# Graph attention scores: relu of the unmasked scores first, then one subtract-and-maximum against a mask built on two engines

## The chip, the cores and the metric

The kernel runs on one core of a Trainium2 chip. The core has five engines with queues of their own: TensorE (PE; its weight loads are shown as PEld), VectorE (DVE), ScalarE (ACT), GpSimd (POOL) and SyncE (SP, which here only issues DMA). They run side by side and wait for each other through semaphores. The metric is the device time of one execution in microseconds (us).

## The reference, cut to what matters

Inputs are x (2048 x 256), a dense 0/1 adjacency (2048 x 2048, float32), and the weights of a graph attention layer and of a mixture of eight experts. The change lies in the attention layer:

```python
Wh1 = h @ W[:IN_C]; Wh2 = h @ W[IN_C:]          # h is the layer norm of x
s1 = Wh1 @ a_w;     s2 = Wh2 @ a_w
e = s1[:, None] + s2[None, :] + a_b
e = jnp.where(e >= 0, e, ALPHA * e)             # ALPHA = 0.2
e = jnp.where(adj > 0, e, -9e15)
att = softmax(e, axis=1)
x = x + att @ (h @ fc_w + fc_b)
# then: layer norm, top-2 gate over 8 experts, two-layer FFN, weighted sum, added to x
```

## The kernel before

The program writes out every engine's instruction order by hand; nothing is scheduled for it. In time it goes through: layer norm and transposes of x; s2 as a row that is the same on all partitions (`s2_rows`, 128 x 2048); the values h @ fc_w + fc_b (`value`, 16 blocks); attention over 16 row tiles of 128 rows; a second layer norm and routing; the experts, tile by tile. All that comes after attention waits for its end.

A row tile t is 128 rows by 2048 columns. Its scores go through four engines:

- SP loads the adjacency rows into one of two buffers (`adj_sb`, parity of t), as soon as the score pass of t - 2 has freed it (line 333); a weight load follows each.
- DVE, `mask` (line 861): adjacency to 0 or -9e15, whole row, in place.
- DVE, `spread_s2` (line 871): z = mask + s2, with the row's maximum, one pass of 128 x 2048. In the trace it is CUSTOM_DVE_ANT_0, followed by a short read of the accumulator.
- ACT, `relu_row` (line 541) and `relu` (line 547, two halves): 4 x relu(z + what s1 gives), which with z makes the leaky relu.
- POOL, `leaky`: the row's maximum and its negation (lines 425, 428), and z + relu in two halves (line 433, 128 x 1024 each); `total` (line 419) adds up the row's sum of exponents.
- ACT, `exponent` (line 557), two halves, with the sum of each.
- PE, `turn` (line 1243): 16 transposes in four quarters q, to PSUM. ACT, `round_turned` (line 521): the rounded high part, and DVE, `rest_turned` (line 876): the remainder. PE, `attend` (line 1255): 12 products per quarter.
- DVE, `finish_rows` (lines 882, 885) and `statistics` (line 825) when a tile is done.

The order within one iteration t of the attention loop, before the change:

- PE: for q in 0 to 3: attend(t, q), turn(t+1, q).
- ACT: exponent(t+1, half 0), round_turned(t, 2), relu_row and relu(t+2, half 0), round_turned(t, 3), exponent(t+1, half 1), round_turned(t+1, 0), relu(t+2, half 1), round_turned(t+1, 1).
- DVE: rest_turned(t, 2), finish_rows(t-1), mask(t+3), statistics(t-1), rest_turned(t, 3), rest_turned(t+1, 0), spread_s2(t+3), rest_turned(t+1, 1).
- POOL: total(t-2), leaky(t), tile after tile.

Ahead of the loop comes a prologue in which the scores of tiles 0 to 2 are made between the evictions of the values: for each value block ACT does `round_value`, DVE does `rest_value` (lines 916, 918), and PE's block t waits for rest_value of block t - 4.

Of the kernel before, what the change touches and what calls it, by code (L numbers as in the profile page):

```python
# [23 lines left out]
P = 128  # L24
SLOPE = 0.2
MASKED = -9000000000000000.0
# [6 lines left out]
def graph_attention_experts(nc, x, adj, gnn_w, a_w, a_b, fc_w, fc_b, gate_w, gate_b, w1, b1, w2, b2, out):  # L33
# [24 lines left out]
    HOTS = 8  # L58

    WARM_START, WARM_SPLIT, WARM_NORM, WARM_CHOICE, WARM_RANK, WARM_GATHER = 42, 4, 6, 20, 33, 24  # L60
    CONSTS = 11
# [3 lines left out]
    with ctx:  # L65
# [27 lines left out]
        z_max = sb("z_max", [P, 2])  # L93
        relu_max = sb("relu_max", [P, 2])
        e_max = sb("e_max", [P, 2])
        neg_max = sb("neg_max", [P, 2])
        half_sums = sb("half_sums", [P, T, 2])
# [34 lines left out]
        relu_part = at("relu_part", LOW + 56 * K, [P, N])  # L132
# [128 lines left out]
        mask_ready = sem("mask_ready"); z_ready = sem("z_ready"); relu_ready = sem("relu_ready")  # L261
        e_max_ready = sem("e_max_ready"); e_ready = sem("e_ready"); probs_ready = sem("probs_ready")
# [10 lines left out]
        neg_max_ready = sem("neg_max_ready"); b2_zero = sem("b2_zero"); b2_hi = sem("b2_hi"); b2_lo = sem("b2_lo")  # L273
        b2_selected = sem("b2_selected")
        tables = sem("tables"); experts_known = sem("experts_known"); one_rows = sem("one_rows")
        pool_passed = sem("pool_passed")
# [32 lines left out]
        def _(sp):  # L309
# [35 lines left out]
            sp.wait_ge(e_ready, 2 * T)  # L345
# [12 lines left out]
        def _(pool):  # L358
# [28 lines left out]
            pool.memset(minus_one[:, :], -1.0).then_inc(consts, 1)  # L387
            pool.memset(cum_blocks[:, 0:1], 0.0).then_inc(consts, 1)
# [1070 lines left out]
```

## Time and profile before

| | |
|---|---|
| median of 3 runs | 494.41 us (493.51 to 495.2) |
| span of the profiled execution | 494.0 us |
| PE busy | 464.6 us (94%) |
| DVE busy | 371.9 us (75%) |
| ACT busy | 321.4 us (65%) |
| POOL busy | 273.9 us (55%) |

Busy shares are averages over stages with different limits, so a change in one stage is read from that stage's windows and timelines. In a timeline each row has the start, the duration, the engine, the line of the kernel, the operation, the tiles written and read, and their shapes; "idle" is the time in which the engine stood before it, with what released it. Instructions of the same kind in a row are merged (x2). An engine's next instruction often starts a little before the recorded end of the one before; the time from start to start is what an instruction costs its queue. Spans on POOL are rough, and an instruction that was issued but could not proceed counts as busy.

### The profile page before, as it was taken

The page shows a single profiled execution, that of the slowest core. Times are in us where ns is not written, and L with a number is a line of the kernel's source. Part 1 is how long each engine was busy: PE and PEld are TensorE (multiplying, and loading weights), DVE is VectorE, ACT ScalarE, POOL GpSimd, SP SyncE. Part 2 cuts the span into 40 slices and gives each one's busy share as a digit, 9 for nine tenths or more (in the row PEclk, how much of TensorE's full clock was granted, in tenths as well). Part 3 has the DMA queues.
Part 4 walks back from the last instruction along what each step waited for, and adds up shares of the span by engine and source line. Part 5 has one row for each costly group of instructions (what it writes and reads, how often), then busy time and mean ns, then how long its engine had stood idle before and what let it go on. Part 6 is the DMA issues. An engine that isn't in the chain of part 4 may idle for free.

```text
span 494.0 us, 11124 instructions
## 1 busy us (share of the span) xinstructions
PE 464.6 (94%) x3633; PEld 437.5 (89%) x3633; DVE 371.9 (75%) x644; ACT 321.4 (65%) x582; POOL 273.9 (55%) x246
## 2 busy tenths in 40 slices
PE   7699999999999999986999999999999999999991
PEld 7588899989898994976999999999999999999981
DVE  5968799999998773882787787887877777556670
ACT  1557788888888865011776666666666666679980
POOL 2308699999999800177235555555555544456222
PEclk9989999999999999998999999999999999999997
DMA  7406345463639009962112222212222222231100
GB/s 257 164 5 251 129 158 226 148 234 139 243 135 332 1 29 324 349 195 75 33 17 46 43 38 42 41 34 42 42 42 40 42 32 34 33 44 30 16 3 2
DMA packets 28402, 50.53 MB, mean 102 GB/s; under 512 B 3618, under 2 KB 23028, under 8 KB 26324
## 3 DMA queue, kind: packets, MB, share of 16 engines
q1 hardware_dynamic: 20884, 40.83, 23.5%
q0 software_dynamic: 7488, 9.32, 11.3%
q8 instruction: 17, 0.28, 0.2%
q14 instruction: 13, 0.11, 0.1%
HBM read 41.74 MB, written 9.31 MB: 103 GB/s over the span
## 4 chain that ended last, share of the span: by engine, by line
PE 49%; DMA 1%; DVE 1%; issue 1%; POOLq 0%; ACT 0%; POOL 0%; DVEq 0%; ACTq 0%
PE bank L1409 22%; PE bank L1371 18%; PE bank L1388 5%; PE bank L1354 2%; PE bank L1414 2%; DMA out<-y_sb,add_now 1%; DMA x_rows<-xn_dram,gather_now 1%; POOLq L65 0%; DVE h_lo L1127 0%; DVE w_lo L1102 0%; DVE w_lo L1082 0%; DVE h_hi L1125 0%; ACT w_hi L521 0%; POOL x_rows L470 0%; ACT y_sb L731 0%
## 5 line engine op out<-in xcount | busy, mean ns | idle before, releaser
L486 POOL DMA_INDIRECT out<-y_sb,add_now x39 | 71.2, 1827 | 108.9 <-ACT y_sb L731 89.4
L433 POOL TENSOR_TENSOR z<-z,relu_part 128x1024 f32<-128x1024 f32 x32 | 106.5, 3348 | 2.8 <-ACT relu_part L547 2.5
L721 ACT ACTIVATE h_full<-bank,b_cols 128x256 f32<-128x256 f32 (+1 forms) x184 | 69.5, 444 | 50.4 <-DVE h_lo L1127 48.2
L521 ACT ACTIVATE w_hi<-w_sb 128x1024 fp32r x76 | 78.1, 1058 | 15.4 <-PE bank L1371 13.7
L1409 PE MATMUL bank<-w_hi,h_hi 128*128 128x256 f32 x304 | 86.6, 285 | 0.9 <-DVE w_lo L1102 0.9
L1409 PE MATMUL bank<-w_lo,h_hi 128*128 128x256 f32 x304 | 86.0, 283 | 0.0
L1409 PE MATMUL bank<-w_hi,h_lo 128*128 128x256 f32 x304 | 85.9, 283 | 0.0
L1255 PE MATMUL bank<-v_hi,pt_hi 128*128 128x256 f32 x256 | 77.9, 304 | 4.5 <-DVE pt_lo L876 2.7
L1371 PE MATMUL bank<-xt_hi,w_hi 128*128 128x256 f32 x256 | 74.6, 291 | 0.0
L1371 PE MATMUL bank<-xt_hi,w_lo 128*128 128x256 f32 x256 | 73.1, 286 | 0.0
L1371 PE MATMUL bank<-xt_lo,w_hi 128*128 128x256 f32 x256 | 73.1, 285 | 0.0
L1255 PE MATMUL bank<-v_hi,pt_lo 128*128 128x256 f32 x256 | 72.4, 283 | 0.0
L1255 PE MATMUL bank<-v_lo,pt_hi 128*128 128x256 f32 x256 | 72.3, 282 | 0.0
L1102 DVE TENSOR_TENSOR w_lo<-w_sb,w_hi 128x1024 fp32r<-128x1024 f32 x44 | 52.0, 1223 | 22.4 <-ACT w_hi L521 22.3
L1409 PEld LDWEIGHTS bank<-w_hi,h_hi 128*128 128x128 f32 x304 | 58.3, 192 | 1.1 <-issue 1.1
L1409 PEld LDWEIGHTS bank<-w_lo,h_hi 128*128 128x128 f32 x304 | 58.3, 192 | 0.0
L1409 PEld LDWEIGHTS bank<-w_hi,h_lo 128*128 128x128 f32 x304 | 58.3, 192 | 0.0
L1255 PEld LDWEIGHTS bank<-v_hi,pt_hi 128*128 128x128 f32 x256 | 48.8, 191 | 10.0 <-DVE pt_lo L876 8.6
L1125 DVE CAST h_hi<-h_full 128x512 fp32r<-128x512 f32 x78 | 34.4, 441 | 30.6 <-PE bank L1409 26.5
L470 POOL DMA_INDIRECT x_rows<-xn_dram,gather_now x39 | 43.5, 1114 | 24.0 <-issue 14.4
L1127 DVE TENSOR_TENSOR h_lo<-h_full,h_hi 128x512 fp32r<-128x512 f32 x78 | 54.3, 696 | 2.7
L1371 PEld LDWEIGHTS bank<-xt_hi,w_hi 128*128 128x128 f32 x256 | 49.8, 195 | 0.2 <-ACT h_full L721 0.2
(197 smaller groups left out, 1072.1 us busy)
## 6 DMA issues: line engine op xcount, KB each, us to landing
adj_sb<-adj SPq DMA_DIRECT2D x16, 1024.0 KB, 4.8
w_sb<-L_ffn_W SPq DMA_DIRECT2D x16, 512.0 KB, 5.6
w_sb<-L_ffn_W SPq DMA_DIRECT2D x8, 1024.0 KB, 11.9
x_sb<-x SPq DMA_DIRECT2D x4, 512.0 KB, 5.3
out<-x_sb SPq DMA_DIRECT2D x4, 512.0 KB, 6.5
xn_dram<-xn SPq DMA_DIRECT2D x4, 512.0 KB, 5.3
x_rows<-xn_dram,gather_now POOLq DMA_INDIRECT x39, 2.9
out<-y_sb,add_now POOLq DMA_INDIRECT x39, 3.9
```

The costliest lines, as they stand in the source:

```text
L433: pool.tensor_tensor(z[:, par, cols], z[:, par, cols], relu_part[:, cols], ALU.add)\
L470: pool.indirect_dma_start(out=x_rows[:, par, h, :], out_offset=None, in_=xn2_dram, in_offset=bass.IndirectOffsetOnAxis(ap=gather_now[:, pa ...
L486: pool.indirect_dma_start(out=out, out_offset=bass.IndirectOffsetOnAxis(ap=add_now[:, par, h:h + 1], axis=0), in_=y_sb[:, par, h, :], in_o ...
L521: return act.activation(dst, src, ACT.Copy)
L721: act.activation(h_full[:, b % 2, i * n:(i + 1) * n], h_bank[k][:, i * n:(i + 1) * n], ACT.Relu, bias=b1_cols[:, bass.ds(e * FB + m * b + ...
L1102: vec.tensor_tensor(lo[:, rows, :].unsqueeze(1), w2_sb[:, bass.ds(e, 1), rows, :], hi[:, rows, :].bitcast(F32).unsqueeze(1), ALU.subtract) ...
L1125: vec.tensor_copy(hi, full).then_inc(h_hi_ready, 1)
L1127: vec.tensor_tensor(h_lo[:, blocks, cols], full, hi.bitcast(F32), ALU.subtract)\
L1255: mm = pe.matmul(attn_bank[par][:, 0:D], left[:, q, cols], right[:, block_j, :], start=(block_j == 0 and n == 0), stop=(block_j == T - 1 a ...
L1371: mm = pe.matmul(h_bank[b][:, i * TILE:(i + 1) * TILE], left[:, d, cols], right[:, par, d, :], start=(n == 0), stop=(n == len(passes) - 1))
L1388: mm = pe.matmul(h_bank[k][:, i * P:(i + 1) * P], w1_full[:, d, cols], xt_full[:, par, d, 0:P], start=(d == 0), stop=(d == DB - 1))
L1409: mm = pe.matmul(y[:, 0:D], left[:, fb, rows], right[:, fb, :], start=(fb == 0 and right is hi and left is h_hi), stop=False)
```

## The change

The leaky relu is taken before the mask. All scores are scaled down by 2^-53, so that the mask is a plain 0 or 1, which stands for -2^53, about -9e15, after scaling back. With a = "no edge" (0 or 1):

- ACT: z = relu(s2 and s1) straight from `s2_rows`, in two halves, for tile t+3 (it was t+2), with no input from DVE. relu_row is gone.
- DVE, `mask`: left half only, a - s2 in one pass with two inputs. It stands at tile t+2 (it was t+3).
- POOL, `mask_right`: right half, in two passes (compare, then subtract s2).
- DVE, `score`: z = z - (a - s2) with the row's maximum, one pass of 2048, for tile t+2 (it was t+3). It waits for both halves of the mask and both of the relu.
- POOL, `negate`: the maximum scaled back and negated, one small pass. POOL's order is mask_right(t+2), total(t), negate(t+2). Its adds are gone.
- ACT, `exponent`: scales back as it reads; it waits for the negation.
- The buffer `relu_part` is gone; the prologue's order is rewritten to match; both first masks now wait for s2.

```diff
-MASKED = -9000000000000000.0
+SHRINK = 2.0 ** -53
...
+            pool.memset(unscale[:, :], -1.0 / SHRINK).then_inc(consts, 1)
...
-            def leaky(t, par):
-
-                pool.wait_ge(relu_ready, 3 * t + 1)
-                pool.tensor_tensor(e_max[:, par:par + 1], z_max[:, par:par + 1],
-                                   relu_max[:, par:par + 1], ALU.add).then_inc(e_max_ready, 1)
-                pool.wait_ge(e_max_ready, t + 1)
-                pool.tensor_tensor(neg_max[:, par:par + 1], e_max[:, par:par + 1], minus_one[:, :], ALU.mult)\
+            def mask_right(t, par, turn):
+
+                pool.wait_ge(adj_in[par], 16 * turn + 16)
+                pool.sem_inc(pool_passed, 1)
+                pool.tensor_scalar(adj_sb[:, par, HALVES:], adj_sb[:, par, HALVES:], 0.0, None, ALU.is_le)\
+                    .then_inc(no_edge_right, 1)
+                pool.wait_ge(no_edge_right, t + 1)
+                pool.tensor_tensor(adj_sb[:, par, HALVES:], adj_sb[:, par, HALVES:], s2_rows[:, HALVES:], ALU.subtract)\
+                    .then_inc(mask_ready_right, 1)
+
+            def negate(t, par):
+
+                pool.wait_ge(z_ready, t + 1)
+                pool.tensor_tensor(neg_max[:, par:par + 1], top_scaled[:, par:par + 1], unscale[:, :], ALU.mult)\
                     .then_inc(neg_max_ready, 1)
-                for half in range(2):
-                    cols = slice(half * N // 2, (half + 1) * N // 2)
-                    pool.wait_ge(relu_ready, 3 * t + 2 + half)
-                    pool.tensor_tensor(z[:, par, cols], z[:, par, cols], relu_part[:, cols], ALU.add)\
-                        .then_inc(e_ready, 1)
-
-            leaky(0, 0)
-            leaky(1, 1)
-            with pool.Fori(1, T // 2) as k:
+
+            pool.wait_ge(s2_ready, QUADS)
+            for t in range(2):
+                mask_right(t, t, 0)
+            for t in range(2):
+                negate(t, t)
+            with pool.Fori(0, T // 2 - 1) as k:
                 for par in range(2):
-                    total(2 * k + par - 2)
-                    leaky(2 * k + par, par)
+                    mask_right(2 * k + par + 2, par, k + 1)
+                    total(2 * k + par)
+                    negate(2 * k + par + 2, par)
...
             def relu(t, par, half):
 
                 cols = slice(half * N // 2, (half + 1) * N // 2)
-                act.activation(relu_part[:, cols], z[:, par, cols], ACT.Relu, scale=(1 - SLOPE) / SLOPE,
+                if not isinstance(t, int) or t > 1:
+                    act.wait_ge(probs_ready, 2 * t + half - 3)
+                    act.sem_inc(act_passed, 1)
+                act.activation(z[:, par, cols], s2_rows[:, cols], ACT.Relu, scale=(1 - SLOPE) / SLOPE,
                                bias=s1_pos[:, bass.ds(t, 1)]).then_inc(relu_ready, 1)
...
             def exponent(t, par, half):
                 cols = slice(half * N // 2, (half + 1) * N // 2)
-                act.wait_ge(e_ready, 2 * t + half + 1)
                 if half == 0:
                     act.wait_ge(neg_max_ready, t + 1)
...
-                act.activation(probs[:, par, cols], z[:, par, cols], ACT.Exp, bias=neg_max[:, par:par + 1],
+                act.activation(probs[:, par, cols], z[:, par, cols], ACT.Exp, bias=neg_max[:, par:par + 1], scale=1 / SHRINK,
...
-                ahead = not static or t + 2 < T
+                ahead = not static or t + 3 < T
...
-                    relu_row(t + 2, par)
-                    relu(t + 2, par, 0)
+                    relu(t + 3, 1 - par, 0)
...
-                    relu(t + 2, par, 1)
+                    relu(t + 3, 1 - par, 1)
...
             def mask(t, par, turn):
 
                 vec.wait_ge(adj_in[par], 16 * turn + 16)
-                vec.tensor_scalar(adj_sb[:, par, :], adj_sb[:, par, :], 0.0, MASKED, ALU.is_le, ALU.mult)\
-                    .then_inc(mask_ready, 1)
+                vec.scalar_tensor_tensor(adj_sb[:, par, 0:HALVES], adj_sb[:, par, 0:HALVES], 0.0, s2_rows[:, 0:HALVES],
+                                         ALU.is_le, ALU.subtract).then_inc(mask_ready, 1)
 
             def masked(t):
+
                 vec.wait_ge(mask_ready, t + 1)
-                if not isinstance(t, int) or t > 1:
-                    vec.wait_ge(probs_ready, 2 * t - 2)
-
-            def spread_s2(t, par):
-
-                vec.tensor_tensor_reduce(z[:, par, :], adj_sb[:, par, :], s2_rows[:, :], 1.0, -3.0e38,
-                                         ALU.add, ALU.max, z_max[:, par:par + 1]).then_inc(z_ready, 1)
+                vec.wait_ge(mask_ready_right, t + 1)
+                vec.wait_ge(relu_ready, 2 * t + 2)
+
+            def score(t, par):
+
+                vec.tensor_tensor_reduce(z[:, par, :], z[:, par, :], adj_sb[:, par, :], 1.0, -3.0e38,
+                                         ALU.subtract, ALU.max, top_scaled[:, par:par + 1]).then_inc(z_ready, 1)
...
-                ahead = not static or t + 3 < T
+                ahead = not static or t + 2 < T
                 if here:
                     rest_turned(t, 2)
                 if not static or t > 0:
                     finish_rows(t - 1, 1 - par)
                 if ahead:
-                    mask(t + 3, 1 - par, half + (3 + par) // 2)
-                    masked(t + 3)
+                    mask(t + 2, par, half + 1)
                 if not static or t > 0:
                     vec.wait_ge(x1_ready, t)
                     statistics(t - 1)
                 if here:
                     rest_turned(t, 3)
+                if ahead:
+                    masked(t + 2)
                 if following:
                     rest_turned(t + 1, 0)
                 if ahead:
-                    spread_s2(t + 3, 1 - par)
+                    score(t + 2, par)
                 if following:
                     rest_turned(t + 1, 1)
...
-            for t in range(2):
-                mask(t, t, 0)
...
             vec.wait_ge(s2_ready, QUADS)
+            for t in range(2):
+                mask(t, t, 0)
+            for t in range(0, 3):
+                rest_value(t)
             masked(0)
-            spread_s2(0, 0)
-            for t in range(0, 4):
+            rest_value(3)
+            score(0, 0)
+            for t in range(4, 6):
                 rest_value(t)
-            spread_s2(1, 1)
-            for t in range(4, 8):
+            masked(1)
+            rest_value(6)
+            score(1, 1)
+            for t in range(7, 13):
                 rest_value(t)
...
```

## Rows read from the trace of the kernel before

**Rows 1.** The page's first part: busy time and share of the span, instructions.

```profile
PE 464.6 (94%) x3633; PEld 437.5 (89%) x3633; DVE 371.9 (75%) x644; ACT 321.4 (65%) x582; POOL 273.9 (55%) x246
```

**Rows 2.** Timeline of PE, where attention and its last tile begin, where it ends.

```profile
55.05 0.39 PE L1255 MATMUL bank<-v_hi,pt_hi 128*128 128x256 f32 x1 [1.06 <-DVE v_lo L918]
...
176.75 0.36 PE L1255 MATMUL bank<-v_hi,pt_hi 128*128 128x256 f32 x1
...
182.59 0.60 PE L1188 MATMUL bank<-ident,xn 128*128 128x128 f32 x4
```

**Rows 3.** Windows: length, busy PE, PEld, DVE, ACT, POOL; granted clock, DMA share, GB/s.

```profile
80.00:100.00 20.00, 19.35 (x157) 18.16 (x156) 18.14 (x25) 16.45 (x27) 19.79 (x13) 1.00 0.55 196
```

**Rows 4.** Timeline of PE, the transposes of two successive quarters where nothing waits.

```profile
62.20 0.60 PE L1243 MATMUL bank<-ident,probs 128*128 128x128 f32 x4
...
64.08 0.60 PE L1243 MATMUL bank<-ident,probs 128*128 128x128 f32 x4
```

**Rows 5.** Timeline of POOL, one tile of the loop.

```profile
75.23 6.79 POOL L433 TENSOR_TENSOR z<-z,relu_part 128x1024 f32<-128x1024 f32 x2
82.00 1.17 POOL L419 TENSOR_TENSOR row_sum<-half_sums  x1
...
83.57 2.40 POOL L433 TENSOR_TENSOR z<-z,relu_part 128x1024 f32<-128x1024 f32 x1
```

**Rows 6.** Timelines of DVE and POOL in the prologue.

```profile
29.14 2.35 DVE L861 TENSOR_SCALAR adj_sb<-adj_sb 128x2048 f32<-128x2048 f32 x2
...
33.49 2.29 DVE L871 CUSTOM_DVE_ANT_0 z<-adj_sb,s_rows 128x2048 f32<-128x2048 f32 x1 [1.36 <-ACT s_rows L601]
...
37.37 6.79 POOL L433 TENSOR_TENSOR z<-z,relu_part 128x1024 f32<-128x1024 f32 x2 [0.52 <-ACT relu_part L547]
...
38.52 3.39 DVE L871 CUSTOM_DVE_ANT_0 z<-adj_sb,s_rows 128x2048 f32<-128x2048 f32 x1
...
39.72 4.43 POOL L433 TENSOR_TENSOR z<-z,relu_part 128x1024 f32<-128x1024 f32 x1
...
44.12 1.17 POOL L425 TENSOR_TENSOR e_max<-z_max,relu_max 128x1 f32<-128x1 f32 x1
45.37 0.19 POOL L428 TENSOR_TENSOR neg_max<-e_max,minus_one 128x1 f32<-128x1 f32 x1
```

**Rows 7.** Timeline of DVE, the same tile of the loop as rows 5.

```profile
76.84 2.93 DVE L871 CUSTOM_DVE_ANT_0 z<-adj_sb,s_rows 128x2048 f32<-128x2048 f32 x1
...
79.70 1.28 DVE L876 TENSOR_TENSOR pt_lo<-bank,pt_hi 128x512 fp32r<-128x512 f32 x2
80.90 0.15 DVE L882 RECIPROCAL row_rcp<-row_sum  x1
...
81.67 1.45 DVE L861 TENSOR_SCALAR adj_sb<-adj_sb 128x2048 f32<-128x2048 f32 x1
83.60 0.43 DVE L825 BATCH_NORM_STATS2 stats<-x_sb  x1 [0.48 <-ACT probs L557]
83.95 0.67 DVE L876 TENSOR_TENSOR pt_lo<-bank,pt_hi 128x512 fp32r<-128x512 f32 x1
```

**Rows 8.** Groups by line and shape, POOL's casts, DVE's two-input pass: busy, mean ns | idle.

```profile
L403 POOL CAST fc_hi<-fc_ext 128x516 fp32r<-128x516 f32 x1 | 0.7, 662 | 4.1 <-DVE c_cols L840 4.1
...
L397 POOL CAST fcb_parts<-fcb_raw 33x256 fp32r<-33x256 f32 x1 | 0.4, 393 | 10.6 <-DMA fcb_raw<-L_gnn_fc_b 10.6
...
L1102 DVE TENSOR_TENSOR w_lo<-w_sb,w_hi 128x1024 fp32r<-128x1024 f32 x44 | 52.0, 1223 | 22.4 <-ACT w_hi L521 22.3
```

**Rows 9.** Timeline of ACT in the loop: exponent, rounding, relu.

```profile
82.22 1.15 ACT L557 ACTIVATE probs<-z,neg_max 128x1024 f32<-128x1024 f32 x1 [0.50 <-POOL z L433]
...
83.37 0.57 ACT L521 ACTIVATE pt_hi<-bank 128x512 fp32r<-128x512 f32 x1
83.85 1.14 ACT L547 ACTIVATE relu_part<-z,s_pos 128x1024 f32<-128x1024 f32 x1
```

**Rows 10.** The page's DMA issues: the adjacency loads, KB each, median us to landing.

```profile
adj_sb<-adj SPq DMA_DIRECT2D x16, 1024.0 KB, 4.8
```

More of the change, by code:

```diff
@@ L58, in graph_attention_experts @@
     HOTS = 8
+    HALVES = N // 2
     WARM_START, WARM_SPLIT, WARM_NORM, WARM_CHOICE, WARM_RANK, WARM_GATHER = 42, 4, 6, 20, 33, 24
-    CONSTS = 11
+    CONSTS = 12
     assert D == 256 and N == 2048 and FB == 8 and TE == P and SLOTS == 2 * FULL + HALF
@@ L92, in graph_attention_experts @@
         s1_pos = sb("s1_pos", [P, T])
-        z_max = sb("z_max", [P, 2])
-        relu_max = sb("relu_max", [P, 2])
-        e_max = sb("e_max", [P, 2])
+        top_scaled = sb("top_scaled", [P, 2])
         neg_max = sb("neg_max", [P, 2])
+        unscale = sb("unscale", [P, 1])
         half_sums = sb("half_sums", [P, T, 2])
@@ L600, in _ @@
                 act.wait_ge(s2_psum, c + 1)
-                act.activation(s2_rows[:, c * BANK:(c + 1) * BANK], wide_bank[c % 2][:, :], ACT.Copy, scale=SLOPE)\
+                act.activation(s2_rows[:, c * BANK:(c + 1) * BANK], wide_bank[c % 2][:, :], ACT.Copy, scale=SLOPE * SHRINK)\
                     .then_inc(s2_ready, 1)
@@ L607, in round_value @@
                 copy(v_hi[:, t, :], value_bank[t % 4][:, 0:D]).then_inc(v_hi_ready, 1)
-            for t in range(0, 2):
-                round_value(t)
+            round_value(0)
+            act.wait_ge(s2_ready, QUADS)
             act.wait_ge(s1_ready, 1)
-            relu_row(0, 0)
             relu(0, 0, 0)
+            round_value(1)
+            relu(0, 0, 1)
             for t in range(2, 4):
                 round_value(t)
-            relu(0, 0, 1)
-            for t in range(4, 8):
+            act.wait_ge(s1_ready, 2)
+            relu(1, 1, 0)
+            round_value(4)
+            relu(1, 1, 1)
+            for t in range(5, 7):
                 round_value(t)
             exponent(0, 0, 0)
-            act.wait_ge(s1_ready, 2)
-            relu_row(1, 1)
-            relu(1, 1, 0)
-            for t in range(8, 10):
+            for t in range(7, 9):
                 round_value(t)
             exponent(0, 0, 1)
-            for t in range(10, 12):
+            act.wait_ge(s1_ready, 3)
+            for t in range(9, 11):
                 round_value(t)
-            relu(1, 1, 1)
+            relu(2, 0, 0)
+            round_value(11)
+            relu(2, 0, 1)
             round_value(12)
@@ L915, in rest_value @@
                 vec.wait_ge(v_hi_ready, t + 1)
[L916 removed]
+                vec.tensor_scalar(s1_pos[:, t:t + 1], value_bank[t % 4][:, D:D + 1], ab_col[:, :], (1 - SLOPE) * SHRINK,
                                   ALU.add, ALU.mult).then_inc(s1_ready, 1)
@@ L927, in _ @@
             vec.wait_ge(s2_ready, QUADS)
+            for t in range(2):
+                mask(t, t, 0)
+            for t in range(0, 3):
+                rest_value(t)
             masked(0)
-            spread_s2(0, 0)
-            for t in range(0, 4):
+            rest_value(3)
+            score(0, 0)
+            for t in range(4, 6):
                 rest_value(t)
-            spread_s2(1, 1)
-            for t in range(4, 8):
+            masked(1)
+            rest_value(6)
+            score(1, 1)
+            for t in range(7, 13):
                 rest_value(t)
-            mask(2, 0, 1)
-            for t in range(8, 12):
-                rest_value(t)
-            masked(2)
-            spread_s2(2, 0)
-            rest_value(12)
             rest_turned(0, 0)
```

15 lines of the change are left out of this document (4 added, 11 removed).

## The prediction

> **What bounds the kernel now.** I read the page's busy shares first, then its slices, then stage windows, then one loop iteration on each engine. TensorE (PE) is busy 94% of the span [rows 1], but the change touches only the attention stage, from PE's first attention product at 55.05 to the first transpose of the next stage at 182.59, 127.5 us [rows 2]. There a window of 20 us shows something else: POOL busy 19.79, PE 19.35, DVE 18.14, ACT 16.45, with the clock granted in full, 1.00, the 2.4 GHz level [rows 3]. Where nothing holds PE, its transposes of successive quarters follow each other by 1.87 us, so that a row tile of four quarters costs 7.49 [rows 4]. The loop runs slower: one tile's POOL adds start at 75.23 and the next tile's at 83.57, 8.34 later [rows 5]. So each looped tile costs PE about 0.85 us of waiting, and POOL, without idle time, sets the pace.
>
> Why POOL needs 8.3 us for two adds is seen by laying its rows beside DVE's. An add alone takes 2.35: the first of the prologue ran from 37.37 to the second's start at 39.72 [rows 6]. The pair in the loop takes 6.79 [rows 5]. DVE's score pass (line 871) takes 2.29 alone (at 33.49, before POOL had work), but 3.39 when it was issued at 38.52 inside that first add: it stood until 39.72 and then ran its 2.2 [rows 6]. The second add, issued at 39.72, took 4.43, about 2.1 more than alone: it stood while the score ran. So the two are exclusive by whole instructions. In the loop, 2 x 2.33 of adds plus 2.13 of score in their midst give the 6.79; then row_sum stands 1.17 behind the mask [rows 5, 7].
>
> **The change part by part.**
>
> *POOL's adds.* Two adds per tile leave, and the small e_max add. In comes, per tile, a compare of half a row (128x1024, one input) and a subtract of it (two inputs); row_sum and the negation stay. The subtract is the add's twin: 2.35. The compare has no row. The nearest one-input POOL row is a cast, 128x516 in 0.66, against 33x256 in 0.39: 1.04 ns per element, so 1.19 at 1024. The far end is a two-input pass, 2.35; the other end, half the cast's slope, 0.65. I take 1.19, since a cast is the nearest in kind [rows 8]. The Trainium skill (GPSIMD Engine Reference, Engine selection) calls one-input work roughly line rate; at 1.2 GHz that is an estimate of 0.9, and the sum below would be some 4 us lower. Its section Performance pitfalls for Q7 kernels has loops that produce a truth value at 2.03 cycles per element before unrolling; an estimate of 1.9 with the fixed part, and some 9 us more. No row of this kernel shows either.
>
> *DVE's mask.* A whole row with one input (2.35 for two in the prologue, 1.45 in the loop [rows 6, 7]) becomes half a row with two inputs. A two-input 128x1024 pass takes 1.22 [rows 8], 1.15 up to the next instruction. So half the width saves DVE nothing. Bounds: 1.07 (half of the score's 2.13) and 1.3.
>
> *DVE's score* stays one two-input pass of 2048. The adds no longer hold it up, so 2.93 falls to 2.29, on an engine that doesn't set the pace.
>
> *ACT* loses the small relu_max; relu (1.14) and exponent (1.15 to the next instruction) keep their sizes [rows 9]. Its new self-waits are for exponents two instructions back: nothing.
>
> *The order* is what costs. Now the score runs three tiles ahead: score(t+3) in iteration t, and exponent(t+1) finds its data ready. After the change score(t+2) runs in iteration t, and exponent(t+2) is the first thing of ACT's next iteration. Queued behind it on ACT is the rounding of quarter 2; DVE's remainder of that quarter waits for the rounding, and behind that remainder stand the finish, the next mask and the next score. POOL's queue has the same turn: the negation waits for the score, and the next tile's compare stands behind it although its adjacency has landed (the load is issued when the score before last has ended, and takes 4.8 us [rows 10]). That gives two rings, each closing once per tile.
>
> Ring A, through ACT: score 2.29, POOL's wake 0.08 (45.29 to 45.37), negation 0.19, ACT's wake 0.20 (adds end at 82.02, exponent at 82.22), exponent with its accumulator read 1.15, rounding 0.57, remainder 0.60, finish 0.77 (80.90 to 81.67), half mask 1.15, statistics 0.35, remainders 0.60 + 0.60: 8.55 [rows 5, 6, 7, 9].
>
> Ring B, through POOL: score 2.29, wake 0.08, negation 0.19, gap 0.08, compare 1.19, gap 0.08, subtract 2.35, which ends 6.26 after the score began. The mask comes up at 5.85 by ring A and, being exclusive with the subtract, starts only at 6.26; then mask 1.15, statistics 0.35, two remainders 1.20: 8.96. This is the longer ring, and is 7.77 + compare.
>
> That the half mask is exclusive with POOL is taken from the score, a two-input DVE pass. The Trainium skill (SBUF — State Buffer, Who interferes with whom) says it of every DVE instruction with two SBUF inputs against a POOL instruction that reads SBUF, and the score's rows agree.
>
> *Sum of the stage.* The first two tiles run at 7.49; from score(2) to score(15) there are 13 intervals at the ring's pace; the last tile, which turns nothing, takes 5.84 (176.75 to 182.59) [rows 2]: 14.98 + 13 x 8.96 + 5.84 = 137.3, against 127.5: +9.8. PE then stands some 1.5 us per tile; its 0.85 of today lie in a window granted 1.00, so I add nothing for the clock [rows 3].
>
> *Prologue.* Today both masks run before the scores' input is complete (29.14), score(0) starts at 33.49, score(1) at 38.52, and rest_value(4) follows it at 41.9 [rows 6]. After it, masks and POOL's four passes can only start at 33.4 and take turns: mask(0) to 34.6, compare to 35.8, mask(1) to 36.9, subtract to 39.3, compare to 40.5. If score(0) gets in then, rest_value(4) comes at 42.7, +0.8; if POOL's second subtract is first, at 45.0, +3.2. TensorE's value passes wait for it, so attention starts that much later. The two requests fall within 0.4 us of each other; I take +2.0.
>
> *Together:* +11.8 on the profiled 494.0, 505.8. The runs' median is 494.41, 0.4 above that span, and what lies around the span is untouched: 506.2.
>
> **The rivals.**
>
> *Dear compare.* If POOL's compare costs as much as a two-input pass, ring B is 10.12: +15.1 on the forecast's stage and 1.2 more in the prologue, 522.5; at a middle of 1.86, about 515. For it: POOL's two-input passes run at half the one-input rate already. Against: the cast row.
>
> *The mask doesn't stand behind the subtract* (it gets through, or the compare is under 0.8 and the subtract is over in time). Then ring A sets 8.55: 14.98 + 111.15 + 5.84 = 132.0, +4.5, with +0.8 in front: 499.7. For it: the two rings differ by 0.41 only.
>
> *Faster.* With POOL unloaded, PE's own 7.49 decides: 15 x 7.49 + 5.84 = 118.2, -9.3, with +0.8: 485.9. It needs ring A to close under the PE pace; to gain 0.3% at all it needs a ring under 8.03. Ring A would have to be 0.52 shorter than its rows, whose largest terms were each read undisturbed. The place would be the exponent: were quarter 2's rounding not behind it, ring A would lose 1.9. ACT's written order puts it there.
>
> *No change:* a ring between 8.03 and 8.3 with a cheap prologue, 494.
>
> **How the numbers follow.** Forecast 0.53, dear compare 0.22, unblocked mask 0.15, faster 0.06, no change 0.04. 0.3% (1.5 us) is about what a measurement of this kernel can tell from no change. Faster 0.06, same 0.05 (no change, and the low edge of the unblocked case), slower 0.89. The range runs from 498, the unblocked case with 1.7 us to spare, to 518, a compare of 2.1; left out are faster, no change and the dear compare's upper third, less than 0.2.
>
> **What would show it.** In the changed kernel's looped tiles: score starts 9.0 apart; POOL idle after row_sum until the score ends; a score pass near 2.29; a half mask lengthened by some 0.4, ending about 1.15 after the subtract does; ACT's exponent of half 0 waiting on POOL's negation; DVE waiting about 1.6 us on the rounding of quarter 2; PE waiting over 1 us per tile on the exponent or the remainder. Wrong would be: score starts under 8.0 apart, PE without waits, a compare far from 1.2, or exponents that don't wait on the negation.

## The result and the profile after

The changed kernel takes 527.3 us (median of 4, 526.84 to 528.52) against 494.41: a ratio of 1.0664, 95% interval 1.0639 to 1.0688. The direction was forecast, the size was not: +32.9 us where the forecast was +11.8, and the time lies 9 us above the range. The profiled execution has a span of 526.8, against 494.0. In two of the experiments below (no_compare, mask_all_on_dve) some executions ran in a slower state, at a mean clock of 0.963 to 0.965, and make the upper end of the ranges given there.

The page's first part for the changed kernel (busy time, share, instructions), to be laid beside [rows 1]:

```profile
PE 471.0 (89%) x3633; PEld 444.1 (84%) x3633; DVE 380.7 (72%) x644; ACT 316.4 (60%) x566; POOL 248.0 (47%) x231
```

POOL is busy 26 us less, as the adds have gone, and PE's share falls. Where the time came from is read from PE's timeline, first attention product and first transpose of the next stage, beside [rows 2]:

```profile
58.19 0.38 PE L1260 MATMUL bank<-v_hi,pt_hi 128*128 128x256 f32 x1 [1.06 <-DVE v_lo L924]
...
214.43 1.91 PE L1193 MATMUL bank<-ident,xn 128*128 128x128 f32 x16
```

Attention is 156.2 us instead of 127.5: +28.7. It begins 3.1 later, and what follows it takes 526.8 - 214.4 = 312.4 instead of 311.4. Together +32.8. A window of the stage (busy PE, PEld, DVE, ACT, POOL, granted clock, DMA share, GB/s), where [rows 3] had four engines near their limit:

```profile
80.00:100.00 20.00, 16.61 (x125) 15.98 (x124) 14.63 (x20) 12.18 (x20) 12.59 (x8) 0.91 0.41 146
```

No engine is full any more: this is a ring of waits. One tile of it on POOL, beside [rows 5]:

```profile
107.47 0.19 POOL L434 TENSOR_TENSOR neg_max<-top_scaled,unscale 128x1 f32<-128x1 f32 x1 [3.76 <-DVE top_scaled L876]
107.62 2.77 POOL L425 TENSOR_SCALAR adj_sb<-adj_sb 128x1024 f32<-128x1024 f32 x1
110.48 2.41 POOL L428 TENSOR_TENSOR adj_sb<-adj_sb,s_rows 128x1024 f32<-128x1024 f32 x1
112.84 1.18 POOL L418 TENSOR_TENSOR row_sum<-half_sums  x1
117.78 0.19 POOL L434 TENSOR_TENSOR neg_max<-top_scaled,unscale 128x1 f32<-128x1 f32 x1 [3.76 <-DVE top_scaled L876]
118.39 2.77 POOL L425 TENSOR_SCALAR adj_sb<-adj_sb 128x1024 f32<-128x1024 f32 x1 [0.42 <-issue]
```

and the same tile on DVE, beside [rows 7]:

```profile
105.11 2.28 DVE L876 CUSTOM_DVE_ANT_0 z<-z,adj_sb 128x2048 f32<-128x2048 f32 x1
...
109.63 0.69 DVE L881 TENSOR_TENSOR pt_lo<-bank,pt_hi 128x512 fp32r<-128x512 f32 x1 [1.63 <-ACT pt_hi L526]
...
111.01 2.96 DVE L865 SCALAR_TENSOR_TENSOR adj_sb<-adj_sb,s_rows 128x1024 f32<-128x1024 f32 x1
113.89 0.41 DVE L829 BATCH_NORM_STATS2 stats<-x_sb  x1
114.23 1.26 DVE L881 TENSOR_TENSOR pt_lo<-bank,pt_hi 128x512 fp32r<-128x512 f32 x2
115.42 2.27 DVE L876 CUSTOM_DVE_ANT_0 z<-z,adj_sb 128x2048 f32<-128x2048 f32 x1
```

Read from start to start, the ring closes like this: score and wake 2.36 (105.11 to 107.47), negation 0.15, **compare 2.86** (107.62 to 110.48), subtract 2.36 (to 112.84), then the mask, which was issued at 111.01 and stood until the subtract had ended, 1.05 (to 113.89), statistics 0.34, two remainders 1.19: score again at 115.42. That is 10.31. Every second tile in the middle of the loop adds 0.45: at 118.39 POOL stood 0.42 with no releaser but "issue"; POOL's loop handles two tiles per turn, and this is where it starts over. The scores of tiles 2 and 15 start at 63.43 and 198.69, so 13 intervals take 135.3, 10.40 each. In two of the 13 (masks at 79.67 and 184.22, 0.15 and 0.11 before the comparison's end) the mask got in ahead of the subtract and took 1.22; these intervals, 10.32 and 9.80, are shorter than others with a turn-over.

ACT in that tile shows the other end of the ring:

```profile
107.87 1.15 ACT L558 ACTIVATE probs<-z,neg_max 128x1024 f32<-128x1024 f32 x1 [4.37 <-POOL neg_max L434]
```

The groups by line and shape (busy, mean ns) give the prices over all tiles:

```profile
L425 POOL TENSOR_SCALAR adj_sb<-adj_sb 128x1024 f32<-128x1024 f32 x16 | 45.3, 2832 | 12.9 <-ACT s_rows L601 9.9 <-issue 2.9
...
L865 DVE SCALAR_TENSOR_TENSOR adj_sb<-adj_sb,s_rows 128x1024 f32<-128x1024 f32 x16 | 41.6, 2608 | 3.3 <-ACT s_rows L601 3.3
L428 POOL TENSOR_TENSOR adj_sb<-adj_sb,s_rows 128x1024 f32<-128x1024 f32 x16 | 40.2, 2515 | 1.3
...
L876 DVE CUSTOM_DVE_ANT_0 z<-z,adj_sb 128x2048 f32<-128x2048 f32 x16 | 36.5, 2283 | 0.0
```

The comparison of half a row costs more than the subtraction with two inputs. The prologue, DVE and POOL, beside [rows 6]:

```profile
32.60 3.20 DVE L865 SCALAR_TENSOR_TENSOR adj_sb<-adj_sb,s_rows 128x1024 f32<-128x1024 f32 x2 [3.28 <-ACT s_rows L601]
...
39.71 2.38 DVE L876 CUSTOM_DVE_ANT_0 z<-z,adj_sb 128x2048 f32<-128x2048 f32 x1
...
32.71 3.75 POOL L425 TENSOR_SCALAR adj_sb<-adj_sb 128x1024 f32<-128x1024 f32 x1 [9.92 <-ACT s_rows L601]
36.54 2.39 POOL L428 TENSOR_TENSOR adj_sb<-adj_sb,s_rows 128x1024 f32<-128x1024 f32 x1
38.90 2.77 POOL L425 TENSOR_SCALAR adj_sb<-adj_sb 128x1024 f32<-128x1024 f32 x1
41.76 2.55 POOL L428 TENSOR_TENSOR adj_sb<-adj_sb,s_rows 128x1024 f32<-128x1024 f32 x1
```

The first score ran at 39.71 in the midst of POOL's second comparison, and neither was held up by more than 0.1 (2.38 and 2.77). PE's timeline has three waits for value remainders there, where the kernel before has none ahead of attention's own:

```profile
38.08 0.39 PE L1236 MATMUL bank<-fc_hi,xn_t_hi 128*128 128x258 f32 x1 [0.30 <-DVE v_lo L924]
...
42.61 0.39 PE L1236 MATMUL bank<-fc_hi,xn_t_hi 128*128 128x258 f32 x1 [0.69 <-DVE v_lo L924]
...
47.67 0.39 PE L1236 MATMUL bank<-fc_hi,xn_t_hi 128*128 128x258 f32 x1 [1.33 <-DVE v_lo L924]
```

The first stands behind the masks, the second behind score 0, the third behind score 1, which could start only when POOL's second subtract had ended (44.27).

### The profile page after: what moved, and what is told of

Same layout as the page of the kernel before. It is cut to its first block and busy times, and to the rows that moved or that the text cites. A ratio compares the mean times of both kernels' runs of the same rounds, so it can differ in the third digit from the quotient of the medians.

```text
span 526.8 us, 11085 instructions
## 1 busy us (share of the span) xinstructions
PE 471.0 (89%) x3633; PEld 444.1 (84%) x3633; DVE 380.7 (72%) x644; ACT 316.4 (60%) x566; POOL 248.0 (47%) x231
## 5 line engine op out<-in xcount | busy, mean ns | idle before, releaser
L1260 PE MATMUL bank<-v_hi,pt_hi 128*128 128x256 f32 x256 | 80.0, 313 | 14.5 <-DVE pt_lo L881 13.4
L1260 PE MATMUL bank<-v_hi,pt_lo 128*128 128x256 f32 x256 | 74.5, 291 | 0.0
L1260 PE MATMUL bank<-v_lo,pt_hi 128*128 128x256 f32 x256 | 74.5, 291 | 0.0
L558 ACT ACTIVATE probs<-z,neg_max 128x1024 f32<-128x1024 f32 x32 | 36.7, 1147 | 58.6 <-POOL neg_max L434 58.4
L1107 DVE TENSOR_TENSOR w_lo<-w_sb,w_hi 128x1024 fp32r<-128x1024 f32 x44 | 51.9, 1222 | 23.8 <-ACT w_hi L526 23.7
L1260 PEld LDWEIGHTS bank<-v_hi,pt_hi 128*128 128x128 f32 x256 | 51.1, 200 | 17.4 <-DVE pt_lo L881 16.0
L881 DVE TENSOR_TENSOR pt_lo<-bank,pt_hi 128x512 fp32r<-128x512 f32 x64 | 42.5, 680 | 28.2 <-ACT pt_hi L526 25.2
L1130 DVE CAST h_hi<-h_full 128x512 fp32r<-128x512 f32 x78 | 33.9, 434 | 29.7 <-PE bank L1414 25.6
L475 POOL DMA_INDIRECT x_rows<-xn_dram,gather_now x39 | 42.0, 1078 | 24.3 <-issue 14.7
```

Source lines behind the costliest of these rows:

```text
L475: pool.indirect_dma_start(out=x_rows[:, par, h, :], out_offset=None, in_=xn2_dram, in_offset=bass.IndirectOffsetOnAxis(ap=gather_now[:, pa ...
L558: act.activation(probs[:, par, cols], z[:, par, cols], ACT.Exp, bias=neg_max[:, par:par + 1], scale=1 / SHRINK, accum_out=half_sums[:, bas ...
L881: vec.tensor_tensor(pt_lo[:, q, :], turn_bank[q][:, :], pt_hi[:, q, :].bitcast(F32), ALU.subtract)\
L1107: vec.tensor_tensor(lo[:, rows, :].unsqueeze(1), w2_sb[:, bass.ds(e, 1), rows, :], hi[:, rows, :].bitcast(F32).unsqueeze(1), ALU.subtract) ...
L1130: vec.tensor_copy(hi, full).then_inc(h_hi_ready, 1)
L1260: mm = pe.matmul(attn_bank[par][:, 0:D], left[:, q, cols], right[:, block_j, :], start=(block_j == 0 and n == 0), stop=(block_j == T - 1 a ...
```

## The experiments

Three questions were open after the traces: whether the comparison's price is all of the miss; whether it is the operation or the instruction that is dear; and what the 3.1 us ahead of the loop are. Each ratio is to the kernel before on the same chip. Times are medians.

**A copy in place of the comparison** (copy_for_compare).

```diff
-                pool.tensor_scalar(adj_sb[:, par, HALVES:], adj_sb[:, par, HALVES:], 0.0, None, ALU.is_le)\
+                pool.tensor_copy(adj_sb[:, par, HALVES:], adj_sb[:, par, HALVES:])\
```

> POOL's compare (2.77 us in the changed kernel) is replaced by a copy of the same half row onto itself; nothing else. The mask of the right half is then the raw adjacency, so the result is not the reference's. Theory 'price': the prediction's rings were right and only the compare was sized wrong. A one-input copy at the cast's slope takes 1.19; the ring through POOL closes in 7.77 + 1.19 = 8.96, the subtract still holds up the mask, and the time is the one predicted, 503 to 509. Rival 'elsewhere': the extra 21 us over the prediction come from the exponent's place on ACT, or from TensorE standing still and being granted a lower clock; then a cheaper compare leaves the time above 515.

508.74 us (507.71 to 510.29), ratio 1.0291 (1.0261 to 1.0321). The group of the pass:

```profile
L425 POOL COPY adj_sb<-adj_sb 128x1024 f32<-128x1024 f32 x16 | 17.6, 1100 | 12.3 <-ACT s_rows L601 8.4 <-issue 2.7 <-DMA adj_sb<-adj 1.3
```

1.10 us, close to the 1.19 that the prediction had taken from the casts, and the time is close to its 506.2, but in part by accident. The expected ring, with the mask held up by the subtract, is there in the middle of the loop only in every second tile; in the others the mask runs free:

```profile
106.39 1.22 DVE L865 SCALAR_TENSOR_TENSOR adj_sb<-adj_sb,s_rows 128x1024 f32<-128x1024 f32 x1
...
114.97 1.63 DVE L865 SCALAR_TENSOR_TENSOR adj_sb<-adj_sb,s_rows 128x1024 f32<-128x1024 f32 x1
```

Scores are 8.56 and 9.00 apart, where ring A alone gives 8.55 and POOL's turn-over, 0.39 here, comes in every second tile. The stage takes 135.2 (59.80 to 194.99), 21.0 less than in the changed kernel; but attention starts 1.6 later, with a granted clock of 0.74 from 40 to 60. So of the 32.9 us of loss 18.6 go with the comparison's price, net of what this clock takes back.

**The pass left out** (no_compare): the compare's three lines are removed.

> POOL's compare and the wait on it are left out; the subtract works on the raw adjacency, so the result is not the reference's. Price: the subtract is over at about 5.0 after the score began, before the mask comes up at 5.85, so the ring through ACT sets the pace, 8.55 per tile, and the prologue costs about 1: 498 to 502, still slower than before the change. Elsewhere: above 515. If the time falls below 494, the ring through ACT was overestimated.

503.29 us (499.99 to 508.15), ratio 1.0212 (1.0152 to 1.0271). Two scores in DVE's timeline:

```profile
103.12 2.28 DVE L873 CUSTOM_DVE_ANT_0 z<-z,adj_sb 128x2048 f32<-128x2048 f32 x1
...
111.69 2.28 DVE L873 CUSTOM_DVE_ANT_0 z<-z,adj_sb 128x2048 f32<-128x2048 f32 x1
```

8.57 apart: the prediction's ring A, 8.55 from rows of before alone. The median is above the expected 498 to 502; the profiled execution, 499.99, is the shortest of the four, and even it is longer than any of the kernel before on that chip (at most 494.89). So a comparison that costs nothing would have left the kernel slower by 1 to 2%: the order of the work costs by itself.

**Arithmetic in place of the comparison** (affine_for_compare): 1 - adjacency, the same result on 0/1 input.

```diff
-                pool.tensor_scalar(adj_sb[:, par, HALVES:], adj_sb[:, par, HALVES:], 0.0, None, ALU.is_le)\
+                pool.tensor_scalar(adj_sb[:, par, HALVES:], adj_sb[:, par, HALVES:], -1.0, 1.0, ALU.mult, ALU.add)\
```

> POOL's compare becomes adjacency times -1 plus 1, the same numbers by arithmetic, same instruction form with two operations. Price: if it is the comparison that is dear on POOL, this pass takes 1.2 to 1.6 and the time is 504 to 512; if it is the form of the instruction, it takes 2.7 or more and the time stays at 526 or above.

509.7 us (505.98 to 511.33), ratio 1.0292 (1.024 to 1.0344).

```profile
L425 POOL TENSOR_SCALAR adj_sb<-adj_sb 128x1024 f32<-128x1024 f32 x16 | 17.7, 1107 | 14.2 <-ACT s_rows L601 9.9 <-issue 2.8 <-DMA adj_sb<-adj 1.4
```

The same instruction on the same tile takes 1.11 with two arithmetic operations and 2.77 with one comparison. The operation is dear, not the form. (One arithmetic operation alone in that form was not run.)

**Rounding ahead of the exponent** (rounding_first), with the comparison left as it is; this opens ring A and lets the mask come before the subtract.

```diff
-                if following:
-                    exponent(t + 1, 1 - par, 0)
                 if here:
                     round_turned(t, 2)
+                if following:
+                    exponent(t + 1, 1 - par, 0)
```

> ACT rounds quarter 2 ahead of the exponent of half 0 (two lines exchanged); all work stays, the dear compare too. Price, with the rings as predicted: DVE's remainder, finish and mask no longer wait for the exponent; the mask comes up about 4.0 after the score began, before the subtract (5.5), and is over when the subtract starts. What is left behind the subtract is one remainder: 2.29 + 0.08 + 0.19 + 0.08 + 2.77 + 0.08 + 2.35 + 0.05 + 0.60 = 8.5 per tile instead of 10.5, 499 to 504. Rival 'POOL alone': the ring closes through compare, subtract, mask, statistics and two remainders whatever ACT does; then nothing changes, 525 to 529.

507.82 us (505.36 to 510.21), ratio 1.0287 (1.0253 to 1.032). POOL, then DVE, in one tile, with one more row of DVE from the tile before:

```profile
108.62 2.77 POOL L425 TENSOR_SCALAR adj_sb<-adj_sb 128x1024 f32<-128x1024 f32 x1 [0.42 <-issue]
111.47 2.40 POOL L428 TENSOR_TENSOR adj_sb<-adj_sb,s_rows 128x1024 f32<-128x1024 f32 x1
...
105.04 0.69 DVE L881 TENSOR_TENSOR pt_lo<-bank,pt_hi 128x512 fp32r<-128x512 f32 x1 [1.53 <-POOL adj_sb L428]
...
109.83 1.22 DVE L865 SCALAR_TENSOR_TENSOR adj_sb<-adj_sb,s_rows 128x1024 f32<-128x1024 f32 x1
...
114.19 0.69 DVE L881 TENSOR_TENSOR pt_lo<-bank,pt_hi 128x512 fp32r<-128x512 f32 x1 [1.97 <-ACT z L549]
```

The mask now runs in the midst of the comparison and takes 1.22: it no longer stands behind anything. That POOL's queue alone sets the pace (the rival) falls; the gain is 19.5 us with the dear comparison still there. The expected 499 to 504 was missed: scores are 8.70 and 9.16 apart instead of 8.5, by the loop's 0.42 every second tile and 0.3 between the subtract's end (113.87) and the next remainder. The profile puts that remainder's wait down to ACT's z, a relu of the tile after, for which it does not wait; in the tile before it names POOL's subtract.

**Both** (affine_rounding_first).

> Both edits that gained 18 to 20 us alone, together: the mask's right half by arithmetic (1.11 us on POOL) and ACT's rounding of quarter 2 ahead of the exponent. Theory 'exclusive': a DVE pass with two inputs and a POOL pass with two inputs exclude each other, a POOL pass with one input does not hold DVE up. Then the cheap pass lets the subtract start at 3.7 after the score, before the mask comes up at 4.0; the subtract ends at 6.2, and mask, statistics and two remainders follow: 8.9 per tile, 505 to 511, no better than either edit alone. Rival 'free': without exclusion the two gains add up, the ring falls under 8 and the time under 496.

507.75 us (504.79 to 509.88), ratio 1.0276 (1.0226 to 1.0326). The gains don't add up, and the time is in the expected range: with a short first pass the mask meets the subtract again (2.94 and 3.41 instead of 1.22), and scores are 8.57 and 9.02 apart.

**The half mask one tile earlier** (mask_one_ahead): as the last, and DVE makes mask(t+3) after score(t+2) and quarter 1's remainder.

> As the run before, and DVE's half mask is made one tile ahead, right behind score and remainder, so that it falls beside POOL's one-input pass and not behind the subtract. Exclusive: behind the subtract only one remainder is left, POOL's ring is 7.1; the ring through ACT (score 2.3, negation 0.5, exponent 1.15, relu 1.1, rounding 0.5, exponent 1.15, rounding 0.6, remainder 0.6) sets about 8.0: stage 125, 2.7 less than before the change, prologue 2 to 4 more: 492 to 498. Rival: if the mask's place is not what costs, 504 or more.

500.9 us (500.4 to 501.44), ratio 1.0138 (1.0119 to 1.0158). Scores 8.10 and 8.35 apart, attention 127.3 us, as in the kernel before; yet 500.9, above the expected 492 to 498, since attention starts at 61.08. The windows ahead of it:

```profile
40.00:45.00 5.00, 2.69 (x16) 2.06 (x15) 5.00 (x9) 2.93 (x7) 1.46 (x2) 1.00 0.08 10
45.00:55.00 10.00, 10.00 (x39) 8.43 (x39) 4.58 (x12) 4.99 (x9) 3.75 (x4) 0.50 0.76 311
```

PE stood for 2.3 of 5 us, and then the granted clock was 0.50, the 1.2 GHz level, for 10 us in which PE was the busy engine. The loss had moved out of the loop.

In the loop, POOL and DVE show a difference between the two one-input passes:

```profile
101.86 1.05 POOL L425 TENSOR_SCALAR adj_sb<-adj_sb 128x1024 f32<-128x1024 f32 x1
102.99 3.25 POOL L428 TENSOR_TENSOR adj_sb<-adj_sb,s_rows 128x1024 f32<-128x1024 f32 x1
...
102.15 1.83 DVE L865 SCALAR_TENSOR_TENSOR adj_sb<-adj_sb,s_rows 128x1024 f32<-128x1024 f32 x1
```

The mask, issued 0.29 after POOL's arithmetic pass, stood until that had ended (102.91) and ended 1.07 later; the subtract then stood behind the mask. The arithmetic pass excludes a two-input pass of DVE, where the comparison in rounding_first did not; the run before had been expected to show no hold by a pass with one input.

**Both relus last** (relu_last): as the last, with ACT's two relu halves behind the roundings of quarters 0 and 1, and POOL's first passes before s2 is there.

> As the run before, and ACT does both relu halves, which are wanted only a tile later, behind the roundings; and the two first inversions of the prologue run before s2 is there. The ring through ACT loses 1.1 and is 6.8, so TensorE's own 7.49 to 7.6 per tile sets the pace: stage about 119, 8.5 less than before the change, prologue 2 to 3 more: 487 to 491, faster than both kernels. Rival: if TensorE's standing was due to anything else than the rings, it stays above 494.

502.23 us (502.05 to 503.18), ratio 1.0168 (1.0149 to 1.0186): far from 487 to 491. Scores are 7.82 and 8.36 apart and attention takes 125.1 us (63.98 to 189.06), 2.4 less than before, where 8.5 less was expected: in the tiles that take 8.36 POOL's arithmetic stands behind the mask (111.99, 1.97 us), and the remainder and the score (116.76, 117.37) follow the subtract's end (116.40) as in rounding_first. And attention starts 8.9 late, behind these windows:

```profile
35.00:45.00 10.00, 6.72 (x23) 5.17 (x23) 8.02 (x15) 5.68 (x10) 2.15 (x2) 0.59 0.00 0
45.00:55.00 10.00, 10.00 (x35) 7.97 (x35) 5.04 (x13) 5.16 (x10) 3.75 (x4) 0.50 0.80 296
```

**The whole mask on DVE** (mask_all_on_dve): POOL's two passes are gone, ACT's order is that of relu_last.

```diff
-                vec.scalar_tensor_tensor(adj_sb[:, par, 0:HALVES], adj_sb[:, par, 0:HALVES], 0.0, s2_rows[:, 0:HALVES],
+                vec.scalar_tensor_tensor(adj_sb[:, par, :], adj_sb[:, par, :], 0.0, s2_rows[:, :],
                                          ALU.is_le, ALU.subtract).then_inc(mask_ready, 1)
```

> The whole mask as one two-input DVE pass of 2048 (2.21), POOL's two passes gone, ACT in the order of the run before, the mask in its old place. No exclusion is left. DVE's own work is 2.21 + 2.21 + 4 x 0.60 + 0.77 + 0.35 = 7.94 per tile, which sets the pace: stage 124, prologue 1 to 2 more: 491 to 495. Rival: if the half on POOL is worth its trouble, this is slower than the run before by 3 to 5 us.

492.46 us (489.96 to 499.03), ratio 0.9982 (0.9951 to 1.0014): no change that can be told. Mask and score fill DVE:

```profile
102.51 2.28 DVE L861 SCALAR_TENSOR_TENSOR adj_sb<-adj_sb,s_rows 128x2048 f32<-128x2048 f32 x1
106.23 2.28 DVE L871 CUSTOM_DVE_ANT_0 z<-z,adj_sb 128x2048 f32<-128x2048 f32 x1
110.42 2.28 DVE L861 SCALAR_TENSOR_TENSOR adj_sb<-adj_sb,s_rows 128x2048 f32<-128x2048 f32 x1
```

Tiles are 7.91 apart, which is DVE's own work; attention runs from 54.57 to 177.14, 122.6 us, with the clock at 1.00. Taking the relu first is no loss in itself, once ACT's order is changed too. Against relu_last, which has half of the mask on POOL and makes it a tile earlier, 9.8 us are gained, most of it ahead of attention, which relu_last starts 9.4 later, behind 0.50.

**The first two masks on DVE** (masks_first_on_dve): the changed kernel, but for tiles 0 and 1 DVE makes the whole mask and POOL none.

> The changed kernel with one edit ahead of the loop: the masks of tiles 0 and 1 are made whole by DVE, one pass of two inputs each, and POOL begins its halves with tile 2. The loop keeps the comparison on POOL. Theory (the prologue's loss comes from POOL's four passes in turn with the scores): attention's first product comes at about 54.6, where it stands in the kernel with the whole mask on DVE, 3.6 earlier than the 58.2 of the changed kernel; score starts in the loop stay 10.5 apart, and the time is 523 to 525. Rival (the loss in front is the rearranged order of ACT and DVE, whoever makes the masks): attention starts near 58 and the time stays at 526 to 529.

525.51 us (524.14 to 530.04), ratio 1.0666 (1.0624 to 1.0708): not to be told from the changed kernel's 1.0664. In the profiled execution the scores are still 10.3 and 10.6 apart, and attention runs from 55.58 to 211.48, 155.9 us. The windows from 40 to 60, first of the changed kernel, then of this one, then of rounding_first:

```profile
40.00:60.00 20.00, 16.92 (x94) 13.89 (x93) 12.02 (x31) 12.52 (x26) 9.84 (x7) 0.88 0.43 159
```

```profile
40.00:60.00 20.00, 18.33 (x123) 15.54 (x124) 14.31 (x34) 15.64 (x31) 5.72 (x5) 1.00 0.41 159
```

```profile
40.00:60.00 20.00, 16.95 (x116) 14.34 (x115) 13.13 (x33) 13.99 (x28) 8.87 (x7) 1.00 0.43 159
```

Attention's start of 55.58 looks like the theory's gain, but it isn't one: rounding_first has all four passes on POOL and starts attention at 55.62. The stretch is to be counted from DVE's first instruction that reads s2, since that comes at different times: before 33.49 to 55.05, 21.6 us; the changed kernel 32.60 to 58.19, 25.6; masks_first_on_dve 31.76 to 55.58, 23.8; rounding_first 31.61 to 55.62, 24.0. The last two had a granted clock of 1.00. So the masks behind s2 cost 2.2 to 2.4 us whoever makes them (with DVE making them whole, PE waits 1.05, 0.48 and 0.61 for remainders), and the rest of the changed kernel's 4.0, some 1.7, goes with the lower clock, 0.88 from 40 to 60: rounding_first has the same order ahead of the loop and the full clock, and its waits there are the same (0.31, 0.68, 1.32). In the loop the clock is worth next to nothing: the stage takes 155.9 at 1.00 and 156.2 with the dips, as PE waits there anyway.

**The same edit on mask_one_ahead** (one_ahead_masks_first_on_dve).

> The kernel mask_one_ahead, with the masks of tiles 0 and 1 made whole by DVE ahead of the loop. In mask_one_ahead PE stood for 2.3 of the 5 us from 40 to 45, the granted clock was 0.50 (the 1.2 GHz level) from 45 to 55, and attention began at 61.1. Theory (the rest of its loss lies ahead of the loop: a stand and the lower clock behind it): the granted clock stays at 1.00 from 45 to 55, attention begins at 54 to 56, the scores of the loop stay 8.1 to 8.4 apart, and the time is 494 to 496. Rival (the lower clock comes from elsewhere, such as the adjacency load that lands from 45 to 55): the clock is 0.50 there again and the time 499 to 502.

501.58 us (495.82 to 502.7), ratio 1.0123 (1.0074 to 1.0173). The rival holds: attention starts at 61.75, again at the lower level:

```profile
40.00:55.00 15.00, 15.00 (x53) 12.08 (x53) 8.63 (x21) 8.60 (x16) 3.93 (x5) 0.50 0.56 211
```

The clock fell at about 38, and up to there DVE and POOL do the same in the same order as in masks_first_on_dve, where the clock stayed at 1.00. One of the four executions had a mean clock of 0.986 and took 495.82; the others, at 0.965 to 0.969, took 501.4 to 502.7. So the same program gets either level, and the difference is about 6 us; masks_first_on_dve, at 1.00, starts attention 6.2 earlier, which fits. Only one of the four was profiled, so where the others lost the clock is not shown, and what decides it stays open.

**A quarter of the mask on POOL** (last_quarter_on_pool): mask_all_on_dve, but in the loop POOL makes the last 512 columns with the arithmetic pass.

> The kernel mask_all_on_dve, but in the loop POOL makes the last 512 columns of the mask (product and sum, then subtract), DVE the first 1536; the masks of tiles 0 and 1 are made whole by DVE. Theory (in mask_all_on_dve the scores were 7.91 apart by DVE's own work of 7.94; POOL's two passes fall between score and mask, where DVE waits for a rounding and reads nothing from SBUF): DVE's mask falls from 2.2 to 1.7, the scores come 7.5 to 7.7 apart, bounded by PE's 7.49, and the time is 487 to 491. Rival (any two-input pass of POOL in the loop meets a two-input pass of DVE and gives the gain back): scores 7.9 apart or more, 492 to 495.

490.36 us (488.54 to 495.52), ratio 0.9945 (0.9915 to 0.9974): the one kernel here that is faster than both, by 0.5% against the kernel before. DVE's masks and scores, and the window beside [rows 3]:

```profile
86.20 2.28 DVE L876 CUSTOM_DVE_ANT_0 z<-z,adj_sb 128x2048 f32<-128x2048 f32 x1
...
90.38 2.23 DVE L864 SCALAR_TENSOR_TENSOR adj_sb<-adj_sb,s_rows 128x1536 f32<-128x1536 f32 x1
...
94.06 2.28 DVE L876 CUSTOM_DVE_ANT_0 z<-z,adj_sb 128x2048 f32<-128x2048 f32 x1
```

```profile
80.00:100.00 20.00, 19.90 (x170) 19.70 (x169) 19.32 (x27) 16.59 (x27) 11.00 (x12) 1.00 0.55 197
```

Scores are 7.57 and 7.86 apart; PE is full. The stage takes 120.1 us (58.96 to 179.05), 7.4 less than before, of which its prologue gives 3.9 back in the profiled execution, at a granted clock of 0.50 from 40 to 45. The mask meets the end of POOL's subtract a little (2.23 and 1.93, 1.75 alone), and more in the turn that starts POOL's loop over: so the rival's effect is there, but small.

## Why the prediction was wrong, step by step

*What bounds the kernel before* held: POOL's adds and the score were in each other's way. Without the adds the score takes 2.28 (forecast 2.29).

*The compare* is the step that failed: "The compare has no row ... I take 1.19, since a cast is the nearest in kind", with 2.35 as the far end. It takes 2.77, and 2.86 to the next instruction. Taking a two-input pass as the dearest that a one-input pass can be was an assumption, which no row showed; the comparison is dearer than the two-input subtract. A compare far from 1.2 was among the prediction's own signs of being wrong. With 2.77 in its place, the prediction's own sum gives 506.2 + 13 x 1.58 = 526.7, without the prologue's share, which the rival put at 1.2 for a compare of 2.35. That this is so near to 527.3 is in part luck: the ring's other terms were 3.1 too long over the 13 intervals, and the turn-over, the prologue and what follows attention took 1.2, 1.1 and 1.0 more. The dear-compare rival, with a chance of 0.22, named the mechanism and stopped at 522.5. The Trainium skill (GPSIMD Engine Reference, Engine selection) calls one-input work roughly line rate: copy (1.10) and arithmetic (1.11) come near the 0.9 estimated from it, the comparison does not. The same page of the Trainium skill (Performance pitfalls for Q7 kernels) was nearer, and the estimate from it, 1.9, was still too low.

*Ring B* was right as a mechanism. POOL's queue (negation, compare, subtract), then the half mask behind the subtract, then the score, is what the timelines show. Term by term the rest is 0.24 shorter than forecast (smaller gaps; the mask 1.05 instead of 1.15), the compare 1.59 longer: 10.31 against 8.96. Ring A, 8.55, was confirmed by no_compare at 8.57. But at the forecast's price the two rings are nearer than it had them: in copy_for_compare the subtract holds the mask up in every second tile only. The half mask costs 1.22 alone, within its bounds; in the loop it was lengthened by 1.7 to 2.2 in 11 of the 13 intervals, not by 0.4, since the subtract that it stands behind ends so much later.

*The sum of the stage* was short by 18.9 (156.2 against 137.3), and the 13 intervals are 18.8 of it (135.3 against 116.5). The loop's turn-over of 0.42 on POOL was not foreseen; with the two tiles in which the mask got in ahead of the subtract, it leaves the 13 intervals 1.2 above 13 x 10.31.

*The prologue*: "+2.0", between 0.8 and 3.2, came out at 3.1, which is the sum of three things. The masks behind s2 cost 2.2 to 2.4 at a clock of 1.00, near the forecast, though not by the two ways that it weighed: score 0 did get in ahead of POOL's second subtract (39.71 against 41.76), the cheap end, but then score 1 stood behind that subtract and held the values back by 1.33 more. The lower clock cost some 1.7. And s2 was there 0.9 earlier than in the profiled execution before, whose clock was 0.80 from 26 to 34 us (0.88 after the change).

*"I add nothing for the clock"* was right in the loop and wrong ahead of it: the row chosen for it was of the loop and said nothing of the prologue, where what PE loses delays the next stage.

*The exclusion of DVE and POOL* was taken as holding for every POOL pass. For subtract, copy and arithmetic it fits the rows; the comparison lets a DVE pass run beside it, at least after its start. It made little difference to the sum, since in the changed loop a two-input pass of DVE is issued during the comparison in two tiles only, at its very end (79.67 and 184.22).

## What to carry to other kernels

Where an operation has no row, don't take the dearest row at hand for a bound: the comparison cost more than any row of its size; a price with 13 repetitions in a ring deserves the wide range. When work is moved to an engine whose next step waits for its own result, write the ring out and close it: ring A came within 0.02 us of its measurement (8.55, 8.57), ring B, with the comparison as measured, within 0.23 (10.54, 10.31). And look separately at the stretch ahead of the loop, since relu_last gained 2.4 us in its stage and lost 8.9 ahead of it.

## What the runs showed of the hardware

- POOL, 128x1024 float32, one input: copy 1.10, multiply and add 1.11, is_le 2.77. A two-input subtract of that size takes 2.36. So a comparison costs 1.7 more than the arithmetic that gives the same 0 or 1.
- Arithmetic on POOL holds up a two-input pass of DVE for its whole length: in mask_one_ahead the mask took 1.83 instead of 1.22 behind it. A copy and a mask hold each other up too: in copy_for_compare the copy at 31.28, issued 0.08 after a mask, took 2.05 instead of 1.10, and the next mask 2.06. The comparison did not for its whole length: a score of 2.38 at 39.71 in the changed kernel, and a mask of 1.22 at 109.83 in rounding_first, ran inside it. The Trainium skill (SBUF — State Buffer, Who interferes with whom) has a DVE instruction with two SBUF inputs contend with a GpSimd instruction that reads SBUF; the arithmetic agrees, the comparison's rows do not beyond its start, and they decide. Where the first of two masks and the comparison began within 0.11 us (32.60 and 32.71), the comparison took 0.98 longer and the second mask 2.06; the score issued 0.81 into a comparison took 0.10 longer, and masks issued 0.88 (73.79 in rounding_first) or more into one took no longer. A hold of about 0.9 at the comparison's start would fit, an estimate from these rows; it was not tried.
- POOL's loop of two tiles stood 0.42 with no releaser when it started over behind a negation (0.39 in copy_for_compare, 0.23 to 0.26 in no_compare, masks_first_on_dve and last_quarter_on_pool); why it differs stays open.
- Ahead of attention the granted clock was 1.00 in some executions and at or near 0.50 (the 1.2 GHz level) in others, for 3.5 us in the changed kernel to some 20 in relu_last. In one_ahead_masks_first_on_dve the two kinds are about 6 us apart; in last_quarter_on_pool executions go from 488.54 at a mean clock of 0.989 to 495.52 at 0.966. In mask_one_ahead and relu_last a stretch in which PE stood came before the fall, but it doesn't decide it: from 34 to 38, PE was busy 2.95 us in masks_first_on_dve, after which the clock stayed at 1.00, and 2.89 in one_ahead_masks_first_on_dve, after which it was 0.50.
